# Expert products of a two-layer mixture of experts: weights as the stationary operand, from a staged copy

## Chip, cores and metric

The kernel runs on one core of a Trainium2 chip. The metric is the device time of one execution in microseconds, as the median of several runs. All tensors are float32, and the matrix products are float32 products. Engines are called PE (TensorE), DVE (VectorE), ACT (ScalarE), POOL (GpSimd) and SP (SyncE).

## What is computed

The input is 4 x 256 tokens of width 256. Two layers follow, each a mixing step and a mixture of experts, each with a layer norm ahead and a gate behind:

```python
x = x + tanh(g_xattn[0]) * L0_xattn(ctx, layernorm(x))     # a state-space scan with a context gate
x = x + tanh(g_ffn[0])   * L0_ffn(layernorm(x))            # 32 experts, top 6, hidden 176
x = x + tanh(g_xattn[1]) * L1_xattn(layernorm(x), ctx)     # one attention of width 256
x = x + tanh(g_ffn[1])   * L1_ffn(layernorm(x))            # 16 experts, top 2, hidden 128
```

In `L0_ffn` an expert is `max(x @ w1 + b1, 0) @ w2 + b2`, and a token's six experts are weighted by their renormed softmax; two shared experts are added. In `L1_ffn` an expert is `(silu(x @ Wg) * (x @ Wu)) @ Wd`, and one shared expert of the same form is added.

## The kernel before

One program is written out by hand, one block per engine, and the engines meet by semaphores that only count up. The order on each engine is the order of the code; there is no planner.

A mixture of experts goes through these stages.

- Routing. PE computes logits, DVE picks the top choices and gives each pair of token and expert a slot; experts fill tiles of 128 slots, 79 tiles in layer 0 and 31 in layer 1. Slots that no pair takes are padding. A sum of one-hot products on PE ("map" matmuls, one-hots made by DVE and some by ACT) gives `tok_of`, the token of each slot; padding slots come out as token 0, so they all read row 0 of the normed rows.
- Gathers. For every tile POOL issues one indirect DMA, which brings 128 rows of `xn_rows` (256 values and the token's weights) into a slot of a ring of 38 slots. It waits for the gather four before to land, and from tile 38 on for `hid_made` of the tile that held the slot.
- The tile loop, on PE, ACT and DVE at once. On PE, step t has: `rows_in(t+1)`, two transposes of the rows; `up(t)`, two matmuls with the transposed rows stationary and the expert's weights moving (N=176 in layer 0, N=256 in layer 1), so that the hidden values come out with the tokens on the partitions; `hidden_in(t-1)`, transposes of the hidden values that DVE copied from PSUM; `down(t-2)`, the second product. ACT copies the transposed rows (L1004), applies bias and ReLU to the transposed hidden values in layer 0 (L1013) or copies them in layer 1, where it also makes the gate's tanh (L1030). DVE takes the token's weight from the row (`wcol`, L1836), copies the hidden values, or multiplies them with the gate, and scales the product into `yt` (L1825). SP stores `yt` to `y_rows` and waits for that store (L649, L652).
- Combine. When the last tile that choice k of token block j needs is stored, POOL issues an indirect DMA which adds the 128 rows of `y_rows` into `xs[:, j]` (L798): 8 blocks times 6 choices in layer 0, 8 times 2 in layer 1. In layer 0 this runs beside the tile loop and the attention of layer 1, and DVE's `combine_step(j)` then waits for block j's six; in layer 1 it ends the kernel: SP stores block j when its two are in.

PE's code of a step reads so:

```python
for t in range(ly.tiles + 2):
    if t + 1 < ly.tiles:
        rows_in(t + 1)
    if t < ly.tiles:
        up(t, owners[t])
    ...
    if 1 <= t <= ly.tiles:
        hidden_in(t - 1)
    if t >= 2:
        down(t - 2, owners.pop(t - 2))
```

Of the kernel before, what the change touches and what calls it, by code (L numbers as in the profile page):

```python
# [115 lines left out]
class LoopSemaphores:  # L116


    def __init__(self, new):
# [5 lines left out]
        self.hid_made = new("hid_made")  # L125
        self.hidT_psum = new("hidT_psum")
# [15 lines left out]
        self.acc_in = [new(f"acc_in{j}") for j in range(8)]  # L142

# [42 lines left out]
class Layer:  # L186


    def __init__(self, i, done, slot_done, gathered, E, K, tiles, s, rows, y_rows, logits, cut, above, chosen, key,
                 row_i, tile_i, slot_i, tile_h, slot_f):  # L190
        self.i = i
        self.done = done
        self.slot_done = slot_done
        self.gathered = gathered
# [12 lines left out]
        self.tile_i = tile_i  # L207
        self.slot_i = slot_i
        self.tile_h = tile_h
        self.slot_f = slot_f  # L210


def flamingo_two_layer_kernel(nc, io, out):
# [26 lines left out]
    MAIN, MID, LATE = 26, 5, 7  # L240
    RING = MAIN + MID + LATE
    HELD = 19
    assert TILES1 <= MAIN + MID

    with ExitStack() as stack:
# [10 lines left out]
        xn_rows0 = nc.dram_tensor("xn_rows0", [T, DM + E0], F32, kind="Internal").ap()  # L256
        xn_rows1 = nc.dram_tensor("xn_rows1", [T, DM + E1], F32, kind="Internal").ap()
# [11 lines left out]
        count_i = sb("count_i", [P, NT], I32)  # L269
        drop = sb("drop", [P, P], BF16)  # L270
        tokid = sb("tokid", [P, NT])
# [109 lines left out]
        sb("xn_gap", [P, 3584], on=r3g)  # L381
# [5 lines left out]
        hold5 = sb("hold5", [P, 7680], on=r3)  # L387
# [52 lines left out]
        hid = sb("hid", [P, 2, DM], on=r3)  # L440
# [22 lines left out]
        for i, (E, K, tiles, H) in enumerate(((E0, K0, TILES0, H0), (E1, K1, TILES1, H1))):  # L463
            layers.append(Layer(
                i=i, done=(0, TILES0)[i], slot_done=[(0, (TILES0 - 1 - r) // R + 1)[i] for r in range(R)],
                gathered=(0, 16 * K0)[i], E=E, K=K, tiles=tiles, s=LayerSemaphores(semaphore, i),
# [16 lines left out]
        def ring_slot(ly, t):  # L483

            return ring[t % RING][:, 0:DM + ly.E]

        def expert(engine, ly, t):

            return nc.values_load(owner_i[0:1, t:t + 1], engines=(engine,), min_val=0, max_val=ly.E - 1,
                                  skip_runtime_bounds_check_because="VectorE clamped it to the experts")  # L490

# [21 lines left out]

        def map_slot(ly, j, k):
# [6 lines left out]
        def map_number(ly, j, k):  # L521

            return j * ly.K + k + 1
# [26 lines left out]
        N_CONSTS = 20  # L550

# [3 lines left out]
        def _(sp):  # L555
# [52 lines left out]
            fills = 0  # L608
# [6 lines left out]

            def store_normed(ly, j, src, stored):

                sp.wait_ge(norm.normed, moe_norm(ly, j))
                sp.dma_start(ly.rows[j * P:(j + 1) * P, 0:DM], src).then_inc(stored, 16)

            def store_weights(ly):

                sp.wait_ge(route.weights_made, ly.i + 1)
                sp.dma_start(ly.rows.rearrange("(j p) d -> p j d", p=P)[:, :, DM:], ly.above).then_inc(ly.s.xn_out, 16)
# [38 lines left out]
            for j in range(NT):  # L663
                sp.wait_ge(lp.acc_in[j], 16 * (K0 + K1))
# [4 lines left out]
        def _(pool):  # L669
# [25 lines left out]
            const(pool.iota(count_i[:], pattern=[[P, NT]], base=0, channel_multiplier=1))  # L695
            const(pool.tensor_copy(tokid[:], count_i[:]))
            const(pool.tensor_scalar(minus_tok[:], tokid[:], -1.0, None, ALU.mult))
# [46 lines left out]
            for ly in layers:  # L744
# [26 lines left out]
                else:  # L771
                    pool.wait_ge(ls.xn_out, 16 * (NT + 1))
                pool.wait_ge(ls.tok_made, 1)


                for t in range(ly.tiles):
                    if t == HELD:
                        pool.wait_ge(ls.based, NT)
                    if t >= R:
                        pool.wait_ge(lp.gathered[t % R], slot_count(ly, t, 0))  # L780
                    if t >= RING:
                        pool.wait_ge(lp.hid_made, ly.done + t - RING + 1)
# [6 lines left out]
                for k in range(ly.K):  # L789
                    for j in range(NT):  # L790
                        last = pool.value_load(last_i[0:1, j * 8 + k:j * 8 + k + 1], min_val=ly.done + 1,
                                               max_val=ly.done + ly.tiles)
                        if ly.gathered + k:
                            pool.wait_ge(lp.acc_in[j], ly.gathered + 16 * k)
                        else:
                            pool.wait_ge(ls.based, NT)
                        pool.wait_ge(lp.stored, last)
                        pool.indirect_dma_start(xs[:, j, :], None, ly.y_rows,  # L798
                                                bass.IndirectOffsetOnAxis(ap=ly.row_i[:, j, k:k + 1], axis=0),
                                                compute_op=ALU.add).then_inc(lp.acc_in[j], 16)  # L800

        @block.scalar
        def _(act):
# [130 lines left out]
            def act_choice(ly, n):  # L934
# [8 lines left out]
                act.activation(slot_hot[:, slot, :], slot_hot[:, slot, :], ACT.Relu, bias=tokid[:, j:j + 1],  # L943
                               scale=minus_tok[:, j:j + 1]).then_inc(a.act_hot_made, 1)

            for ly in layers:
# [59 lines left out]
                def hidden_out(t):  # L1006
                    e = expert(mybir.EngineType.Activation, ly, t) if ly.i == 0 else None
                    act.wait_ge(lp.hidT_psum, ly.done + t + 1)
                    if t >= 2:
                        act.wait_ge(lp.y_psum, ly.done + t - 1)  # L1010
                    if ly.i == 0:
                        for k in range(2):
                            act.activation(hidT[0:HH, t % 2, k], bank[0:HH, 4 + t % 2, k * P:(k + 1) * P], ACT.Relu,  # L1013
                                           bias=b1T[0:HH, k, bass.ds(e, 1)]).then_inc(lp.hidT_made, 1)
                    else:
                        act.copy(hidT[:, t % 2, 0], bank[:, 4 + t % 2, 0:P]).then_inc(lp.hidT_made, 2)

                if ly.i == 0:
                    act.wait_ge(a.hidT_ones, 1)
                    act.wait_ge(s.b1_made, 1)  # L1020
                    act.wait_ge(route.owner_ready, ly.i + 1)
                transpose_out(0)
                for t in range(ly.tiles):
                    if t + 1 < ly.tiles:
                        transpose_out(t + 1)
                    if ly.i == 1:
                        act.wait_ge(lp.h_psum, ly.done + t + 1)
                        if t >= 2:
                            act.wait_ge(lp.hid_made, ly.done + t - 1)
                        act.activation(gate_th[:, t % 2], bank[:, 2 + t % 2, 0:H1], ACT.Tanh,  # L1030
                                       scale=0.5).then_inc(lp.gate_made, 1)
                    if t >= 1:
                        hidden_out(t - 1)
                hidden_out(ly.tiles - 1)

        @block.tensor
        def _(pe):
# [207 lines left out]
            for ly in layers:  # L1245
# [74 lines left out]
                if ly.i == 0:  # L1320
                    shared_out(ly, 3)
                    for n in range(NSH * 2, 2 * NSH * 2):
                        for k in range(2):
                            hidden_half(n, k)
                for j in range(NT):
                    if ly.i == 0 and j == 5:
                        shared_out(ly, 4)
                    for k in range(ly.K):
                        n = map_number(ly, j, k)
                        if (j, k) in by_act[ly.i]:  # L1330
                            pe.wait_ge(ls.hot_made, hot_number(ly, j, 0))
                            pe.wait_ge(a.act_hot_made, 2 * by_act[ly.i].index((j, k)) + 2)
                        else:
                            pe.wait_ge(ls.hot_made, hot_number(ly, j, k))
                        pe.matmul(bank[:, 0, 0:ly.tiles], slot_hot[:, map_slot(ly, j, k), :],
                                  tile_hot[:, j, k, 0:ly.tiles],
                                  start=n == 1, stop=n == NT * ly.K).then_inc(ls.map_used, 1)
                    if ly.i == 1 and j >= 4:
# [15 lines left out]
                def rows_in(t):  # L1354
                    pe.wait_ge(lp.gathered[t % R], slot_count(ly, t, 1))
# [7 lines left out]
                def up(t, e):  # L1363
                    pe.wait_ge(lp.xgT_made, ly.done + t + 1)
                    if t >= 2:
                        pe.wait_ge(lp.hid_made, ly.done + t - 1)
                    for k in range(2):
                        if ly.i == 0:
# [501 lines left out]
```

## Time and profile before

| what | us |
|---|---|
| three runs, median (lowest to highest) | 616.43 (615.8 to 620.4) |
| the profiled execution, its own time | 614.91 |
| span in its trace, with a mean granted clock of 0.844 | 613.1 |
| PE busy / DVE / ACT / POOL | 433.2 / 336.8 / 236.6 / 313.6 |
| POOL's 64 accumulating DMAs (L798), busy | 98.7 |
| POOL's 81 plain gathers (L783), busy | 77.0 |

The times are those of the slowest (here the only) core. A busy time is summed over the span; the stages have different limits, so the rows below are taken stage by stage. By the windows and timelines, layer 0's routing ends at 208, its gathers start at 208.44, its tile loop runs to 415, attention to 431, the combine steps to 475, layer 1's routing to 496, its tile loop to 587, and the last accumulations and the output to 613.

### The profile page before, as it was taken

What the parts mean: (1) busy time and instruction counts of PE and PEld (TensorE: products, weight loads), DVE (VectorE), ACT (ScalarE), POOL (GpSimd) and SP (SyncE); (2) the same over time, 40 slices, a digit from 0 to 9 for tenths busy, and PEclk for the clock granted to TensorE, in tenths of its full rate; (3) what the DMA queues carried; (4) which work ended last, traced back from release to release, by engine and by line L of the source; (5) the groups of instructions that cost most, each with busy time, mean ns of one, the idle gap of its engine ahead of it and who ended that gap; (6) DMA issues with size and microseconds to landing.
All of it is one profiled execution on the core that took longest, in us unless ns stands there. A gap on an engine that the chain in (4) does not pass through costs nothing.

```text
span 613.1 us, 8719 instructions
## 1 busy us (share of the span) xinstructions
PE 433.2 (71%) x1933; PEld 294.6 (48%) x1933; DVE 336.8 (55%) x911; ACT 236.6 (39%) x585; POOL 313.6 (51%) x281
## 2 busy tenths in 40 slices
PE   4971767767999732069999999997587472189920
PEld 3420322323465521059999899983354151068810
DVE  3858999999987600024444344444444950046720
ACT  2393555547643410025555455555322210035400
POOL 4126767767610377724444686888200547600284
PEclk9965999989998885569999999999658776579975
DMA  7978899101010844425569986779921024532365
GB/s 213 198 151 158 261 340 339 54 1 35 0 35 2 232 120 125 119 69 151 145 144 130 130 160 126 143 139 208 297 70 35 1 61 123 97 67 78 98 127 111
DMA packets 82308, 78.05 MB, mean 127 GB/s; under 512 B 11070, under 2 KB 78744, under 8 KB 82264
## 3 DMA queue, kind: packets, MB, share of 16 engines
q1 hardware_dynamic: 67768, 53.17, 30.0%
q0 software_dynamic: 14496, 24.37, 23.1%
q8 instruction: 18, 0.29, 0.2%
q14 instruction: 26, 0.21, 0.1%
HBM read 45.34 MB, written 32.18 MB: 126 GB/s over the span
## 4 chain that ended last, share of the span: by engine, by line
PE 41%; DVE 10%; issue 9%; another core or an unknown queue 8%; POOL 3%; DMA 3%; ACT 2%; POOLq 1%; DVEq 0%; SPq 0%; ACTq 0%
PE bank L1369 7%; PE bank L1395 5%; PE bank L1396 5%; PE bank L1373 4%; PE bank L1359 4%; PE bank L1383 3%; PE bank L1216 2%; DMA y_rows<-yt 2%; POOL xs L798 2%; PE bank L1399 2%; PE bank L1239 2%; DVE slot_hot L1797 2%; DVE state L1540 1%; PE bank L1207 1%
## 5 line engine op out<-in xcount | busy, mean ns | idle before, releaser
L798 POOL DMA_INDIRECT xs<-y_rows,row_i x64 | 98.7, 1542 | 66.6 <-SPq L652 49.2
L783 POOL DMA_INDIRECT xg<-xn_rows,tok_of x81 | 77.0, 950 | 61.6 <-issue 36.3
L1825 DVE TENSOR_SCALAR yt<-bank,wcol 128x256 f32<-128x256 f32 x110 | 53.0, 482 | 82.0 <-PE bank L1396 36.1
L717 POOL TENSOR_TENSOR inflow<-du,b_sb 128x512 f32<-128x512 f32 x64 | 79.7, 1269 | 32.3 <-ACT b_sb L870 30.3
L1004 ACT COPY xgT<-bank 128x256 f32<-128x256 f32 x110 | 40.9, 372 | 97.5 <-PE bank L1359 50.2
L1013 ACT ACTIVATE hidT<-bank,b1T 88x128 f32<-88x128 f32 x158 | 48.8, 357 | 70.4 <-PE bank L1383 28.4
L1540 DVE TENSOR_TENSOR_SCAN state<-bank,inflow 128x512 f32<-128x512 f32 x64 | 74.7, 1204 | 2.2 <-POOL inflow L717 2.2
L1369 PE MATMUL bank<-w,xgT 128*128 x316 | 61.8, 319 | 15.8 <-issue 10.9
L1094 PE MATMUL bank<-prod,ident 128*128 128x512 f32 x128 | 63.2, 618 | 0.0
L1836 DVE COPY wcol<-xg 128x1 f32 x81 | 12.5, 154 | 85.5 <-remote 32.2
L874 ACT ACTIVATE bank<-delta,a_neg 128x510 f32<-128x510 f32 x64 | 44.0, 690 | 39.8 <-DVE state L1540 39.4
L1369 PEld LDWEIGHTS bank<-w,xgT 128*128 128x128 f32 x316 | 48.4, 193 | 16.9 <-issue 16.8
L1395 PE MATMUL bank<-w,hidT 88*128 x158 | 49.2, 393 | 9.7 <-ACT hidT L1013 5.9
L1396 PE MATMUL bank<-w,hidT 89*128 x158 | 48.6, 389 | 0.0
L1383 PE MATMUL bank<-ident,hid 128*88 128x128 f32 x158 | 31.0, 279 | 15.9 <-issue 9.7
L1373 PE MATMUL bank<-wgu,xgT 128*128 x124 | 34.6, 404 | 9.5 <-issue 6.2
L1548 DVE TENSOR_TENSOR prod<-state,bank 128x512 f32<-128x512 f32 x64 | 40.2, 667 | 0.0
L1359 PE MATMUL bank<-ident,xg 128*128 128x128 f32 x162 | 32.6, 284 | 3.5 <-DMA xg<-xn_rows,tok_of 1.9
L1088 PE MATMUL bank<-bcp,eye 128*128 128x512 bf16 x32 | 13.0, 407 | 29.2 <-DVE prod L1548 29.2
L1094 PEld LDWEIGHTS bank<-prod,ident 128*128 128x128 f32 x128 | 24.5, 199 | 18.8 <-issue 16.1
L1396 PEld LDWEIGHTS bank<-w,hidT 89*128 89x128 f32 x158 | 31.0, 196 | 4.6
L1395 PEld LDWEIGHTS bank<-w,hidT 88*128 88x128 f32 x158 | 24.5, 196 | 11.3 <-issue 11.2
(247 smaller groups left out, 733.6 us busy)
## 6 DMA issues: line engine op xcount, KB each, us to landing
y_rows<-yt SPq DMA_DIRECT2D x110, 128.0 KB
y_rows<-ctxT SPq DMA_DIRECT2D x26, 512.0 KB, 7.5
w<-in_L_ffn_rw SPq DMA_DIRECT2D x8, 1408.0 KB
wgu<-in_L_ffn_Wg SPq DMA_DIRECT2D x4, 512.0 KB
wgu<-in_L_ffn_Wu SPq DMA_DIRECT2D x4, 512.0 KB
wd<-in_L_ffn_Wd SPq DMA_DIRECT2D x2, 1024.0 KB
xn_rows<-xn SPq DMA_DIRECT2D x12, 128.0 KB, 1.7
xg<-xn_rows,tok_of POOLq DMA_INDIRECT x81
```

What stands on the lines that cost most here:

```text
L717: pool.tensor_tensor(inflow[:, slot, h], du[:, h, cols(p)], b_sb[:, slot], ALU.mult).then_inc(s.inflow_made, 1)
L783: pool.indirect_dma_start(ring_slot(ly, t), None, ly.rows, bass.IndirectOffsetOnAxis(ap=tok_of[:, t:t + 1], axis=0)).then_inc(lp.gathered[ ...
L798: pool.indirect_dma_start(xs[:, j, :], None, ly.y_rows, bass.IndirectOffsetOnAxis(ap=ly.row_i[:, j, k:k + 1], axis=0), compute_op=ALU.add) ...
L1094: pe.matmul(bank[:, Y_BANK[p][h]], ident[:], prod[:, slot, h], start=False, stop=stop).then_inc(s.y_summed, 1)
L1359: mm = pe.transpose(bank[:, t % 2, k * P:(k + 1) * P], ring_slot(ly, t)[:, k * P:(k + 1) * P], ident[:])
L1369: mm = pe.matmul(bank[:, 2 + t % 2, 0:H0], xgT[:, t % 2, k], w1[:, bass.ds(e, 1), k, :], start=k == 0, stop=k == 1)
L1373: mm = pe.matmul(bank[:, 2 + t % 2, 0:2 * H1], xgT[:, t % 2, k], w[:, bass.ds(e, 1), k, :], start=k == 0, stop=k == 1)
L1383: mm = pe.transpose(bank[0:HH, 4 + t % 2, k * P:(k + 1) * P], hid[:, t % 2, k * HH:(k + 1) * HH], ident[:])
L1395: pe.matmul(dst, hidT[0:HH, t % 2, 0], w2[0:HH, bass.ds(e, 1), 0, :], start=True, stop=False)
L1396: mm = pe.matmul(dst, hidT[0:HH + 1, t % 2, 1], w2[0:HH + 1, bass.ds(e, 1), 1, :], start=False, stop=True)
L1540: dve.tensor_tensor_scan(state[:, h], bank[:, DECAY_BANK[h]], inflow[:, slot, h], 0.0, ALU.mult, ALU.add).then_inc(s.scanned, 1)
L1825: dve.tensor_scalar(yt[:, t % R, :], bank[:, 6 + t % 2, 0:DM], wcol[:, t % 4:t % 4 + 1], None, ALU.mult).then_inc(lp.y_made, 1)
```

## The change

Five things change.

1. The first product of an expert has the weights as the stationary operand and the transposed rows as the moving one. It is four matmuls with N=128 (two halves of the hidden width, two of the contraction), and the hidden values come out transposed. `hidden_in` and the copy ahead of it go; ACT's ReLU (layer 0) reads the bank of up, and in layer 1 DVE writes the gated product to `hidT`. The weights of tile t+2's expert are copied to one of two buffers `staged_w` when tile t's up is done: by DVE in layer 0 (128x352), by ACT in layer 1 (128x512). In layer 0 down lags up by one tile in place of two.
2. The ring has 36 slots in layer 0 and 29 in layer 1, and a slot is freed by the copy of `wcol`.
3. A padding slot on partition p reads row p of 128 rows that lie ahead of the tokens' rows and are filled early by two more DMAs on SP.
4. In the map, the matmuls on ACT's one-hots come two blocks later, and the halves of the shared experts stand elsewhere between the map matmuls.
5. In the combine of layer 0, choices 0 to 3 stay accumulating DMAs, and choices 4 and 5 are plain gathers into ring slots that are free by then, which DVE adds: choice 4 ahead of the combine steps, choice 5 block by block in them. In layer 1 both choices are plain gathers, and DVE adds them behind the tile loop.

```diff
                 def up(t, e):
                     pe.wait_ge(lp.xgT_made, ly.done + t + 1)
-                    if t >= 2:
-                        pe.wait_ge(lp.hid_made, ly.done + t - 1)
-                    for k in range(2):
-                        if ly.i == 0:
-                            mm = pe.matmul(bank[:, 2 + t % 2, 0:H0], xgT[:, t % 2, k], w1[:, bass.ds(e, 1), k, :],
-                                           start=k == 0, stop=k == 1)
...
+                    pe.wait_ge(lp.staged, ly.done + t + 1)
+                    if t >= 4:
+                        pe.wait_ge(lp.hidT_made, 2 * (ly.done + t - 3))
+                    w = staged_w[:, t % 2]
+                    for m in range(2):
+                        for k in range(2):
+                            if ly.i == 0:
+                                dst, at = bank[0:HH, 2 + t % 4, m * P:(m + 1) * P], k * H0 + m * HH
+                            else:
+                                dst, at = bank[:, 2 + t % 4, m * P:(m + 1) * P], (2 * k + m) * H1
+                            mm = pe.matmul(dst, w[:, at:at + (HH, H1)[ly.i]], xgT[:, t % 2, k], start=k == 0, stop=k == 1)
                     mm.then_inc(lp.h_psum, 1)
...
+        def stage_weights(eng, copy, ly, t):
+
+            width = (2 * H0, 4 * H1)[ly.i]
+            w = (w1[:].rearrange("p e k h -> p e (k h)"), wgu[:].rearrange("p (e k) g i -> p e (k g i)", k=2))[ly.i]
+            e = expert(eng, ly, t)
+            copy(staged_w[:, t % 2, 0:width], w[:, bass.ds(e, 1), :]).then_inc(lp.staged, 1)
...
                     if t >= 4:
                         dve.wait_ge(lp.y_made, ly.done + t - 3)
...
+                    dve.tensor_copy(wcol[:, t % 4:t % 4 + 1], ring_slot(ly, t)[:, bass.ds(e + DM, 1)]
+                                    ).then_inc(lp.row_freed, 1)
+                    if ly.i == 0 and t + 2 < ly.tiles:
+                        stage_weights(mybir.EngineType.DVE, dve.tensor_copy, ly, t + 2)
...
+                    (hidden_out, gate_out)[ly.i](t)
+                    if ly.i == 1 and t + 2 < ly.tiles:
+                        stage_weights(mybir.EngineType.Activation, act.copy, ly, t + 2)
...
-                    if t >= RING:
-                        pool.wait_ge(lp.hid_made, ly.done + t - RING + 1)
+                    if t >= RINGS[ly.i]:
+                        pool.wait_ge(lp.row_freed, ly.done + t - RINGS[ly.i] + 1)
...
+                            t = choice_fetch(ly, j, k)
+                            if t == ly.tiles:
+                                pool.wait_ge(lp.row_freed, ly.done + ly.spare + (ly.K - ly.direct) * NT)
+                            pool.wait_ge(lp.gathered[t % R], fetch_count(ly, t, 0))
+                            pool.wait_ge(lp.stored, last)
+                            pool.indirect_dma_start(choice_slot(ly, j, k), None, ly.y_rows, rows
+                                                    ).then_inc(lp.gathered[t % R], 16)
...
+            def add_choice(ly, j, k):
+
+                t = choice_fetch(ly, j, k)
+                dve.wait_ge(lp.gathered[t % R], fetch_count(ly, t, 1))
...
+                dve.tensor_tensor(xs[:, j, :], xs[:, j, :], choice_slot(ly, j, k), ALU.add).then_inc(lp.added, 1)
...
+                if j < NT:
+                    add_choice(layers[0], j, K0 - 1)
                 if with_prev:
-                    dve.wait_ge(lp.acc_in[prev], 16 * K0)
+                    dve.wait_ge(lp.added, choices_added(layers[0], prev, K0 - 1))
...
+                    for k in range(DIRECT, K0 - 1):
+                        for j in range(NT):
+                            add_choice(layers[0], j, k)
                     for j in range(COMBINE_STEPS):
                         combine_step(j)
...
-                dve.tensor_copy(tok_of[:, 0:ly.tiles], bank[:, 0, 0:ly.tiles]).then_inc(ls.tok_made, 1)
+                dve.tensor_scalar(tok_of[:, 0:ly.tiles], bank[:, 0, 0:ly.tiles], tokid[:, 0:1], None,
+                                  ALU.max).then_inc(ls.tok_made, 1)
```

## Rows read from the trace of the kernel before

**Rows 1.** the chain that ended last, shares of the span by engine (the page)

```profile
PE 41%; DVE 10%; issue 9%; another core or an unknown queue 8%; POOL 3%; DMA 3%; ACT 2%; POOLq 1%; DVEq 0%; SPq 0%; ACTq 0%
```

**Rows 2.** windows: start:end, length, busy us (count) per engine, PEclk, DMA share, GB/s

```profile
208.40:267.50 59.10, 18.00 (x75) 12.65 (x73) 5.54 (x19) 3.71 (x11) 40.03 (x42) 0.63 0.46 124
330.00:350.00 20.00, 18.63 (x117) 16.56 (x116) 8.28 (x29) 9.54 (x30) 11.63 (x11) 1.00 1.00 128
350.00:410.00 60.00, 60.00 (x380) 54.28 (x379) 28.14 (x96) 31.02 (x95) 47.46 (x32) 1.00 0.72 142
496.00:541.00 45.00, 15.83 (x58) 10.03 (x56) 8.18 (x28) 4.50 (x16) 29.41 (x31) 0.65 0.48 99
```

**Rows 3.** timeline of PE in layer 0's loop: start us, us, instruction, count

```profile
277.40 0.38 PE L1359 MATMUL bank<-ident,xg 128*128 128x128 f32 x2
277.62 0.76 PE L1369 MATMUL bank<-w,xgT 128*128 x4
...
278.43 0.60 PE L1395 MATMUL bank<-w,hidT 88*128 x2
...
279.30 0.38 PE L1359 MATMUL bank<-ident,xg 128*128 128x128 f32 x2
```

**Rows 4.** timeline of PE in layer 1's loop

```profile
560.51 0.38 PE L1359 MATMUL bank<-ident,xg 128*128 128x128 f32 x2
560.73 1.03 PE L1373 MATMUL bank<-wgu,xgT 128*128 x4
...
561.70 0.60 PE L1399 MATMUL bank<-wd,hidT 128*128 x2
562.14 0.38 PE L1359 MATMUL bank<-ident,xg 128*128 128x128 f32 x2
```

**Rows 5.** timeline of PE in layer 0's routing

```profile
181.51 1.98 PE L1207 MATMUL bank<-router,xnT 128*128 128x32 f32 x16
```

**Rows 6.** timeline of PE, the last up product of layer 0

```profile
410.57 0.76 PE L1369 MATMUL bank<-w,xgT 128*128 x4
```

**Rows 7.** one line of DVE, min/median/max ns; then, from the page, wcol

```profile
L1575 DVE TENSOR_SCALAR xn<-xs,meanvar,rstd x20: 395/412/1030, 179.0 to 473.4; 128x256 f32<-128x256 f32 x20
...
L1836 DVE COPY wcol<-xg 128x1 f32 x81 | 12.5, 154 | 85.5 <-remote 32.2
```

**Rows 8.** timeline of DVE, the last product of layer 0

```profile
414.69 0.48 DVE L1825 TENSOR_SCALAR yt<-bank,wcol 128x256 f32<-128x256 f32 x1 [0.60 <-PE bank L1396]
```

**Rows 9.** timeline of POOL, the seventh gather of layer 0

```profile
216.25 0.95 POOL L783 DMA_INDIRECT xg<-xn_rows,tok_of  x1 [0.30 <-issue]
```

**Rows 10.** costliest groups (the page): busy us, mean ns, idle before and its releaser

```profile
L798 POOL DMA_INDIRECT xs<-y_rows,row_i x64 | 98.7, 1542 | 66.6 <-SPq L652 49.2
L783 POOL DMA_INDIRECT xg<-xn_rows,tok_of x81 | 77.0, 950 | 61.6 <-issue 36.3
```

**Rows 11.** timeline of DVE in the combine steps, idle before in brackets

```profile
433.18 0.16 DVE L1571 RECIPROCAL rstd<-std 128x1 f32<-128x1 f32 x1 [1.99 <-ACT std L917]
...
442.11 0.48 DVE L1689 SCALAR_TENSOR_TENSOR xs<-bank,gates,xs 128x256 f32<-128x256 f32 x1 [2.46 <-PE bank L1216]
```

**Rows 12.** groups of lines, ACT: L853, then 541 to 587

```profile
L853 ACT ACTIVATE exp_v<-exp_v x4: 629/630/630, 33.2 to 41.1; 128x512 f32<-128x512 f32 x4
...
L1004 ACT COPY xgT<-bank 128x256 f32<-128x256 f32 x25 | 9.3, 373 | 8.5 <-PE bank L1359 8.2 <-issue 0.3
...
L1030 ACT ACTIVATE gate_th<-bank 128x128 f32<-128x128 f32 x26 | 7.2, 277 | 14.9 <-PE bank L1373 13.4 <-issue 1.0 <-DVE hid L1844 0.5
```

**Rows 13.** timeline of POOL: 33rd accumulation of layer 0; first, last of layer 1

```profile
404.24 1.54 POOL L798 DMA_INDIRECT xs<-y_rows,row_i  x1 [0.30 <-SPq L652]
...
577.27 1.58 POOL L798 DMA_INDIRECT xs<-y_rows,row_i  x1 [42.27 <-SPq L652]
...
605.01 1.55 POOL L798 DMA_INDIRECT xs<-y_rows,row_i  x1 [0.31 <-issue]
```

**Rows 14.** timeline of DVE in the first burst of gathers

```profile
226.99 0.15 DVE L1836 COPY wcol<-xg 128x1 f32 x1 [9.49 <-remote]
```

More of the change, by code:

```diff
@@ L124, in __init__ @@
         self.half_made = new("half_made")
-        self.hid_made = new("hid_made")
-        self.hidT_psum = new("hidT_psum")
+        self.row_freed = new("row_freed")
+        self.staged = new("staged")
         self.hidT_made = new("hidT_made")
@@ L142, in __init__ @@
         self.acc_in = [new(f"acc_in{j}") for j in range(8)]
+        self.added = new("added")
 class AttentionSemaphores:
@@ L186, with __init__ @@
 class Layer:
-    def __init__(self, i, done, slot_done, gathered, E, K, tiles, s, rows, y_rows, logits, cut, above, chosen, key,
+    def __init__(self, i, done, slot_done, fetch_done, direct, spare, E, K, tiles, s, rows, y_rows, logits, cut, above, chosen, key,
                  row_i, tile_i, slot_i, tile_h, slot_f):
@@ L512, in flamingo_two_layer_kernel @@
         by_dve = [[(j, k) for j in range(NT) for k in range(ly.K) if (j, k) not in by_act[ly.i]] for ly in layers]
+        MAP_LAG = 2
+        map_order = []
+        for ly in layers:
+            order = []
+            for j in range(NT + MAP_LAG):
+                order += [x for x in by_dve[ly.i] if x[0] == j]
+                order += [x for x in by_act[ly.i] if x[0] == j - MAP_LAG]
+            map_order.append(order)
         def map_slot(ly, j, k):
@@ L607, in _ @@
             sp.wait_ge(s.ctxT_made, 2)
-            fills = 0
+            for rows in (xn_rows0, xn_rows1):
+                sp.dma_start(rows[0:P, :], flat(ctxT, rows.shape[1])).then_inc(lp.filled, 16)
+            fills = 2
             for rows in (y_rows0, y_rows1):
@@ L1021, in _ @@
                     act.wait_ge(route.owner_ready, ly.i + 1)
+                if ly.i == 1:
+                    act.wait_ge(a.wgu_in, 160)
+                    act.wait_ge(route.owner_ready, 2)
+                    for t in range(2):
+                        stage_weights(mybir.EngineType.Activation, act.copy, ly, t)
                 transpose_out(0)
@@ L1413, in _ @@
                 owners = {0: expert(PE, ly, 0)}
-                for t in range(ly.tiles + 2):
+                lag = (1, 2)[ly.i]
+                for t in range(ly.tiles + lag):
                     if t + 1 < ly.tiles:
@@ L1819, in _ @@
                 dve.wait_ge(route.owner_ready, ly.i + 1)
+                if ly.i == 0:
+                    dve.wait_ge(s.w1_in, 64)
+                    for t in range(2):
+                        stage_weights(mybir.EngineType.DVE, dve.tensor_copy, ly, t)
                 def y_out(t):
+                    dve.wait_ge(lp.row_freed, ly.done + t + 1)
                     dve.wait_ge(lp.y_psum, ly.done + t + 1)
@@ L1852 @@
+                    if t >= 1 + ly.i:
+                        y_out(t - 1 - ly.i)
+                for t in range(ly.tiles - 1 - ly.i, ly.tiles):
+                    y_out(t)
+            for k in range(K1):
+                for j in range(NT):
+                    add_choice(layers[1], j, k)
 _OUT = ((4, 256, 256), "float32")
```

196 lines of the change are left out of this document (97 added, 99 removed).

## Prediction

> **What bounds the kernel now.** I read the list of cores first (one core, granted clock 0.844), then the chain that ended last [rows 1], then a table of windows by stage [rows 2], then the timelines of PE, POOL and DVE where a stage's bound changes. The chain gives PE 41% of the span, DVE 10%, and 8% to "another core or an unknown queue", which on one core means a wait the profile can't place. The windows say where. From 350 to 410 the expert loop of layer 0 has PE full (60.00 of 60 us, clock 1.00), and the timeline shows the same at 277 [rows 3], so there a tile costs what PE's instructions cost. The stretches before both loops are different: from 208.4 to 267.5 PE is busy for 18.0 of 59.1 us and from 496 to 541 for 15.8 of 45, while POOL issues gathers (42 and 31) back to back. In 330 to 350 PE drops to 18.63 of 20 at a DMA share of 1.00. Layer 1's loop goes by PE too [rows 4]. What ends the kernel, POOL's accumulating DMAs, comes with its term below.
>
> The steady tile of layer 0 [rows 3]: from one transpose group to the next 279.30 - 277.40 = 1.90 us, which is 0.22 (two row transposes) + 0.81 (up, four records with N=176, and two hidden transposes) + 0.87 (down, four records, N=256). In layer 1 [rows 4]: 562.14 - 560.51 = 1.63, that is 0.22 + 0.97 (up and the hidden transpose) + 0.44 (down). The starts matter, not the durations, since the matmuls are pipelined.
>
> **The change part by part.** I sum against the profiled run, 614.91 us (span 613.1, 1.8 around it); the median of the three runs, 616.43, is 1.5 above that, so 1.5 is added at the end.
>
> *Up with the weights stationary, layer 0.* The 0.81 goes; up becomes four matmuls (two halves of H, two of the contraction), eight records with 128 moving columns, in place of four with 176 and two transposes. The nearest row for a record of 128 columns is the row transpose, 0.22 for two, so 0.11 [rows 3]; the floor of a weight load with a short matmul is (1.98 - 0.27)/15 = 0.114 with 0.27 for the last one's own length [rows 5]. Eight are 0.88 to 0.91. The period becomes 0.22 + 0.88 + 0.87 = 1.97: PE does more, not less, since the moved columns go from 4 x 176 + 2 x 128 = 960 to 8 x 128 = 1024. At +0.07 for 75 tiles (from 268 to the last up at 410.57 [rows 6], at 1.90), +5.2 (at 0.107 a record 3.4, at 0.114 7.5). The hidden copy on DVE goes and a staging copy of 128x352 comes, for tile t+2 right after tile t's up. The trace has no such copy; its nearest row, a 128x256 from SBUF to SBUF, takes 412 ns with 395 and 1030 as ends [rows 7], so by size I take 0.5. DVE then has 0.15 + 0.5 + 0.48 per tile (first and third terms from [rows 7, 8]) under a period of 1.97 and a slack of two tiles: nothing, as long as the copy stays under 1.3. ACT's ReLU reads the bank after up instead of after the transposes; its work per tile is unchanged, and down(t-1) stands behind all of up(t), 0.88, which covers it. What now waits for "staged" on PE is up(t), and behind it down(t-1).
>
> *Drain.* Down lags up by one tile in place of two. The last up starts at 410.57 and the last product leaves DVE at 414.69 + 0.48 [rows 6, 8], 4.6 us. After: up 0.88, two ReLU and hops 0.9, down 0.87, hop and copy 0.65: 3.3. So -1.3.
>
> *Ring and padding.* Two slots fewer: POOL issues 42 gathers in a row, 38 slots and four freed [rows 2], at a pitch of 1.25 (0.95 and 0.30 of issue) [rows 9], to about 261, and then stands until DVE frees slots; with 36 slots the row ends two gathers earlier. That is -2.5, if PE recovers when POOL stops, as it does in both bursts; 0 if it does not depend on POOL. Padding slots read rows of their own: the window 330 to 350, where fully padded tiles read one row 128 times, loses 1.37 us of PE [rows 2], so -1.4 (0 if DMA stays full). Two more fills on SP stand ahead of nothing that is due; the wait on them at the first gather has long been met.
>
> *Map order, staging ahead of the loops.* Two copies in front of each loop lie under the first gather's landing: 0, or +1 if not hidden; the one-hot reorder 0 within 0.5, as PE there waits for the last one-hot anyway.
>
> *Combine of layer 0.* 32 accumulating DMAs stay, 16 become plain gathers at 1.25 in place of 1.84 [rows 10], which takes POOL off earlier (its new wait, for the ring slots of tiles up to 60, is met long before 404), but the stage starts from attention and gains nothing from that. Eight adds on DVE come ahead of the first combine step and one with it. The trace shows no 128x256 add of two SBUF operands there; rows of that size take 0.41 to 0.48 [rows 7, 8], nine are 3.7 to 4.3. Part of it is covered by the 1.99 us that DVE waits for ACT's first std [rows 11], so 2.2 to 4.3; I take +3.0. The other seven adds fall into DVE's waits for PE in the steps (2.46 each [rows 11]): nothing while gathers are there in time.
>
> *Layer 1's loop.* 0.97 becomes 0.88 and the period 0.22 + 0.88 + 0.43 = 1.53, if ACT keeps up: transposed rows 0.37, gate 0.28, and the new staging copy of 128x512, whose nearest row takes 0.63 [rows 12]: 1.28, and between them waits and a load of the expert's number that no row prices. So ACT is about level with PE, and the gain per tile between 0.1 and 0. POOL's first step of the tail needs about the 22nd tile, so 22 x 0.1 = 2.2 less to 0; -1.5.
>
> *Tail.* The first accumulation starts at 577.27, the last at 605.01 [rows 13], 15 pitches of 1.85. As gathers: 15 x 1.25 = 18.8 in place of 27.7, -9.0; the last one's own issue is 0.6 shorter [rows 10] and an add of 0.42 and a hop follow it. Behind the last y copies (DVE, 587) eight adds are ready and the rest follow the gathers. -8.8 (-9.6 to -7).
>
> Sum: +5.2 - 1.3 - 2.5 - 1.4 + 3.0 - 1.5 - 8.8 = -7.3, so 607.6 for the profiled run and 609.1 as a median. All low ends give 603.5 and all high ends 618.4, before the 1.5; they don't fall together, and I take 605 to 615.
>
> **A rule against it.** In the rows, DVE's 128x1 copy from SBUF to SBUF holds 154 ns as a mean over 81, though POOL is issuing DMAs in half or more of that time [rows 7, 10]; but a 128x256 operation reached 1030 against 412 [rows 7], so something can hold DVE. The Trainium skill, "SBUF — State Buffer", section "SBUF: two separate sides", says that DVE's copies in a two-port mode, fp32 copies within SBUF among them, and GpSimd hold one pair of ports exclusively, and that a DMA issued from GpSimd starves behind such a copy. The 154 ns speak against a lock for the length of an instruction. By the rows the staging copy adds nothing; by the rule the sum would be that of the third rival below.
>
> **The rivals.** *The gathers of product rows slow the other engines (slower).* In the burst of layer 0, about from the seventh gather (216.25 [rows 9]) on, PE's results arrive late: DVE's copy at 226.99 has waited 9.49 for "remote" [rows 14], and by 268, some 7 us after POOL pauses, it is over; the burst of layer 1 has the same empty PE [rows 2]. Accumulations at 1.84 run under a full PE without it: 350 to 410 holds 32 POOL DMAs [rows 2]. What I can't tell is whether the pitch of 1.25 does it, or the rows that are read. The change makes two new bursts of 16 plain gathers. The first begins where the 33rd accumulation stands, 404.24 [rows 13]; from its seventh, 411.7, the last tile and the attention stage would hang until POOL stops at 424 and 0 to 7 us more, where now it goes on at once: +10 to +15, the last tile's work and a first hand-over still getting through. The second, 577 to 597, would hold the last tiles' copies until 599 to 603, and 16 adds of 0.42 (6.7) then follow, to 606 to 610 where the sum has 597 + 3 of landing + 0.4: +5 to +9. It decides from the seventh gather in a row. Both: 607.6 + 15 to 24 and 1.5 for the median, 624 to 633, about 627; the first alone 619 to 624, the second alone 614 to 618.
>
> *The bursts no longer slow PE (much faster).* If the single row that all padding reads is what clogs them, own rows for padding free PE from 217 on: the loop would follow the gathers' pace and up to 30 us of the 59 and 20 of the 45 [rows 2] come back: 560 to 590. Against it: PE keeps full in the steady loop, where padding is read from the same row.
>
> *Staging is not hidden (no change).* If POOL's DMA issue holds the staging copy, DVE would need up to 0.15 + 1.03 + 0.5 + 0.48 = 2.2 a tile, +0.2 over 37 tiles beside accumulations, +7; or ACT, at 1.65 to 1.7 a tile in layer 1, costs 2 in place of gaining 1.5. Then the tail's gain is eaten: 612 to 617. That the up product doesn't save PE time is no rival any more: it is in the sum.
>
> **How the numbers follow.** A measurement of this kernel tells about 1% from no change, so the bounds are 610.3 and 622.6. Sum as worked out 0.52 (of which 0.33 under 610.3), slowed by the new gathers 0.26 (0.22 above 622.6), bursts freed 0.08, staging not hidden 0.14 (0.02 under, 0.01 above). Faster 0.43, same 0.34, slower 0.23. Forecast 609. The sum's own range is 605 to 615; to hold 8 in 10, it reaches into the slow rival to 626 and on the other side to 600, leaving the freed bursts and the upper part of the slow rival, about 2 in 10, out.
>
> **What would show it.** Right: PE's transposes in layer 0 every 1.97 us and in layer 1 every 1.53 to 1.6; DVE's staging copy at 0.5 with no wait of PE for it; POOL's tail steps 1.25 apart, the last starting about 594 to 596 of a span of 606; the windows 208 to 265 and 496 to 540 as empty as now. Wrong: "remote" waits after 410 or after 585 (the new bursts), PE busy in the stretch 217 to 260 (bursts freed), PE waiting for DVE's or ACT's staging. The weakest terms are the nine adds and the burst's end, where I carry over a dependence that I can't explain.

## The result, and the profile after

The changed kernel takes 637.36 us (median of 10 runs, 628.41 to 640.25) against 614.83 (10 runs, 610.5 to 620.4): a ratio of 1.0323, 95% interval [1.0263, 1.0382]. This ratio compares the means of the fast runs alone, those within 1.5% of the fastest (634.5 us over six runs to 614.7 over nine), which is why it is below the quotient of the two medians, and the profiled execution of the changed kernel, at 638.9 us with a span of 636.9 and a granted clock of 0.823, is one of the slow ones. The kernel is slower by 3%, where 609 was forecast, and lies above the range's end of 626.

The windows of the changed kernel, in the columns of [rows 2]:

```profile
208.00:260.00 52.00, 13.46 (x68) 10.36 (x66) 5.40 (x16) 3.35 (x10) 35.48 (x38) 0.65 0.42 119
270.00:330.00 60.00, 60.00 (x429) 55.12 (x428) 28.32 (x91) 30.35 (x92) 29.14 (x31) 1.00 0.47 143
330.00:350.00 20.00, 20.00 (x146) 18.43 (x145) 9.74 (x31) 9.94 (x31) 13.06 (x11) 1.00 0.54 138
404.00:420.00 16.00, 4.27 (x28) 3.31 (x27) 1.39 (x5) 1.61 (x5) 10.97 (x13) 0.72 0.40 119
450.00:495.00 45.00, 35.49 (x92) 22.02 (x92) 19.85 (x74) 9.03 (x29) 0.00 (x0) 0.50 0.06 21
520.00:565.00 45.00, 14.83 (x76) 11.34 (x74) 6.58 (x23) 5.59 (x14) 29.44 (x31) 0.65 0.35 99
605.00:625.00 20.00, 7.07 (x30) 5.29 (x29) 3.29 (x12) 2.92 (x8) 12.70 (x14) 0.69 0.38 114
```

The two old empty stretches are there as before (first and sixth line). Two new ones stand at 404 to 420 and 605 to 625, each under a burst of POOL's DMAs. The dip at 330 to 350 [rows 2] is gone, with a DMA share of 0.54 for 1.00.

The tile loops themselves, PE's timeline, layer 0 and then layer 1 (beside [rows 3, 4]):

```profile
298.55 0.38 PE L1418 MATMUL bank<-ident,xg 128*128 128x128 f32 x2
298.76 1.03 PE L1434 MATMUL bank<-xgT,staged_w 128*88 128x128 f32 x8
299.64 0.60 PE L1443 MATMUL bank<-w,hidT 88*128 x2
...
300.50 0.38 PE L1418 MATMUL bank<-ident,xg_mid 128*128 128x128 f32 x2
...
585.71 0.38 PE L1418 MATMUL bank<-ident,xg 128*128 128x128 f32 x2
585.93 1.06 PE L1434 MATMUL bank<-xgT,staged_w 128*128 128x128 f32 x8
586.82 0.60 PE L1447 MATMUL bank<-wd,hidT 128*128 x2
587.25 0.38 PE L1418 MATMUL bank<-ident,xg 128*128 128x128 f32 x2
```

The trace shows a float32 product as two records and a transpose as one, so up has eight records for its four matmuls. The up product is 299.64 - 298.76 = 0.88, the period of layer 0 1.95 (forecast 1.97), of layer 1 1.54 (forecast 1.53). The staging copies and the adds, by line (min/median/max ns):

```profile
L503 DVE COPY staged_w<-w x79: 343/344/599, 213.7 to 419.6; 128x352 f32 x79
...
L503 ACT COPY staged_w<-wgu x31: 613/618/619, 521.9 to 617.9; 128x512 f32 x31
...
L1748 DVE TENSOR_TENSOR xs<-xs,xg x32: 410/416/419, 446.2 to 633.3; 128x256 f32<-128x256 f32 x32
```

And the first new burst, the timeline of all engines:

```profile
400.62 1.16 POOL L852 DMA_INDIRECT xg<-y_rows,row_i  x1 [0.30 <-issue]
...
404.62 0.95 POOL L852 DMA_INDIRECT xg<-y_rows,row_i  x1 [0.30 <-issue]
...
409.62 1.11 PE L1434 MATMUL bank<-xgT,staged_w 128*88 128x128 f32 x8 [1.82 <-issue]
...
419.17 0.62 ACT L1065 ACTIVATE hidT<-bank,b1T 88x128 f32<-88x128 f32 x2 [9.60 <-remote]
419.19 0.15 DVE L1908 COPY wcol<-xg 128x1 f32 x1 [12.27 <-remote]
...
427.92 0.48 DVE L1894 TENSOR_SCALAR yt<-bank,wcol 128x256 f32<-128x256 f32 x1 [1.22 <-PE bank L1444]
```

POOL issues the first gather of product rows at 400.62. From the fourth on PE falls behind: ACT and DVE, which both wait for an up product, start together at 419.17, after waits of 9.6 and 12.3 us that the profile can only call "remote". The matmuls' rows show when they were issued, not when they were done. Two engines that start at the same late moment could mean that PE finished late, or that the signal of its end came late. The old burst of layer 0, in the same trace, tells the two apart, since there groups of four, two and eight records follow one another:

```profile
227.12 1.21 PE L1443 MATMUL bank<-w,hidT 88*128 x2 [7.72 <-issue]
...
228.13 1.06 PE L1444 MATMUL bank<-w,hidT 89*128 x2
...
228.98 0.63 PE L1418 MATMUL bank<-ident,xg 128*128 128x128 f32 x2
...
234.77 0.48 DVE L1894 TENSOR_SCALAR yt<-bank,wcol 128x256 f32<-128x256 f32 x1 [7.44 <-remote]
...
239.60 0.37 ACT L1057 COPY xgT<-bank 128x256 f32<-128x256 f32 x1 [12.62 <-remote]
...
240.03 2.01 PE L1434 MATMUL bank<-xgT,staged_w 128*88 128x128 f32 x8 [10.41 <-issue]
...
259.29 0.62 ACT L1065 ACTIVATE hidT<-bank,b1T 88x128 f32<-88x128 f32 x2 [19.31 <-remote]
```

The four records of down, issued from 227.12 on, are followed by DVE 7.65 us later; the two transposes behind them by ACT another 4.83 us later; the eight records of the next up by ACT after 19.26 us. The delay grows with the number of records, 1.9 to 2.4 us for each, so it is PE that works slowly and not a signal that is late by a fixed time. In the new burst the eight records took 9.55 us, 1.2 each.

The last product leaves DVE at 428.40, 13.2 us later than [rows 8] gives for the kernel before.

The tail, POOL's first and last product gather of layer 1 and DVE's adds:

```profile
601.94 0.94 POOL L852 DMA_INDIRECT xg<-y_rows,row_i  x1 [41.89 <-DVE wcol L1908]
...
623.09 0.95 POOL L852 DMA_INDIRECT xg<-y_rows,row_i  x1 [0.30 <-issue]
...
628.22 5.45 DVE L1748 TENSOR_TENSOR xs<-xs,xg 128x256 f32<-128x256 f32 x16
```

The last gather is issued 21 us after the first (27.7 before [rows 13]), but all 16 adds stand behind the last products, which come at 628: the tail from its first DMA to the end is 35.0 us where it was 35.8.

Stage marks, all read from the timelines of DVE and POOL (us; the last column from the page):

| kernel | last product of layer 0 | first `rstd` of the combine | first gather of layer 1 | first DMA of the tail | span |
|---|---|---|---|---|---|
| before | 415.17 | 433.18 | 496.45 | 577.27 | 613.1 |
| after | 428.40 | 450.58 | 521.44 | 601.94 | 636.9 |
| e1, accumulating | 412.68 | 430.41 | 499.08 | 580.01 | 615.9 |
| e10, the same kernel as e1 | 413.44 | 431.38 | 494.74 | 575.48 | 611.4 |
| e8, product gathers spread | 413.50 | 433.05 | 503.90 | 584.63 | 616.6 |
| e2, all gathers spread | 373.91 | 412.20 | 475.96 | 531.48 | 563.6 |
| e4, before with gathers spread | 377.72 | 416.12 | 479.40 | 533.59 | 569.5 |
| e7, two in flight | 372.29 | 442.29 | 512.91 | 570.78 | 608.3 |
| e9, spread where PE works | 370.35 | 411.01 | 474.43 | 528.13 | 557.4 |

Between the spans of before and after lie 23.8 us: +13.2 to the last product, +4.2 to the combine (1.5 by e8 for the adds, and 2.6 in attention, for whose first 5 us PE ran at half clock), +7.6 from the first `rstd` to the first gather of layer 1, -0.3 in layer 1's loop, -0.9 in the tail. The 7.6 goes with the granted clock: PE has 0.50 in all of 450 to 495, while before it had 0.50 from 433 to 455 and 0.80 from 455 to 475. That stretch takes 63.1 to 63.8 us in before, e2, e4, e6, e9 and e10 and 70.6 to 70.9 in after, e5, e7 and e8. In e1, which is the same kernel as e10, it takes 68.7 where e10 has 63.4, so two executions of one kernel can differ here by 5 us. Whether the 7.6 belongs to the change is not shown, and it is counted apart.

### The profile page after: what moved, and what is told of

Read it like the earlier page. It is cut to its first block, busy times and chain, and to the rows that moved or that the text cites. A ratio compares the mean times of both kernels' runs of the same rounds, so it can differ in the third digit from the quotient of the medians.

```text
span 636.9 us, 9165 instructions
## 1 busy us (share of the span) xinstructions
PE 450.3 (71%) x2184; PEld 313.8 (49%) x2184; DVE 350.7 (55%) x943; ACT 248.2 (39%) x585; POOL 296.0 (46%) x281
## 4 chain that ended last, share of the span: by engine, by line
PE 45%; another core or an unknown queue 13%; DVE 10%; issue 7%; ACT 3%; POOL 1%; DMA 1%; ACTq 0%; DVEq 0%; POOLq 0%
PE bank L1434 15%; PE bank L1443 5%; PE bank L1444 5%; PE bank L1418 4%; PE bank L1272 3%; PE bank L1447 2%; PE bank L1263 2%; PE bank L1295 1%; DVE state L1587 1%; PE bank L1254 1%; DVE slot_hot L1860 1%; PE bank L1280 1%; DVE prod L1595 1%; PE bank L1150 1%
## 5 line engine op out<-in xcount | busy, mean ns | idle before, releaser
L1434 PE MATMUL bank<-xgT,staged_w 128*88 128x128 f32 (+1 forms) x880 | 123.3, 286 | 53.0 <-issue 48.7
L1434 PEld LDWEIGHTS bank<-xgT,staged_w 128*88 128x88 f32 (+1 forms) x880 | 109.5, 176 | 57.2 <-issue 51.4
L827 POOL DMA_INDIRECT xg<-xn_rows,tok_of x81 | 77.4, 956 | 63.8 <-issue 41.1
L852 POOL DMA_INDIRECT xg<-y_rows,row_i x32 | 30.7, 958 | 56.6 <-DVE wcol L1908 41.9
L1908 DVE COPY wcol<-xg 128x1 f32 x81 | 12.3, 152 | 78.0 <-remote 48.1
L844 POOL DMA_INDIRECT xs<-y_rows,row_i x32 | 49.4, 1545 | 9.8 <-issue 8.9
L503 DVE COPY staged_w<-w 128x352 f32 x79 | 28.4, 360 | 33.9 <-issue 33.7
L1904 DVE SCALAR_TENSOR_TENSOR hid<-gate_th,bank 128x128 f32<-128x128 f32 x31 | 8.9, 288 | 63.0 <-ACT gate_th L1072 42.3
L794 POOL TENSOR_TENSOR sh_tanh<-sh_tanh,sh_gate 128x512 f32<-128x512 f32 x2 | 2.5, 1265 | 80.1 <-ACT sh_tanh L1031 80.1
```

Source lines behind the costliest of these rows:

```text
L827: pool.indirect_dma_start(ring_slot(ly, t), None, ly.rows, bass.IndirectOffsetOnAxis(ap=tok_of[:, t:t + 1], axis=0)).then_inc(lp.gathered[ ...
L844: pool.indirect_dma_start(xs[:, j, :], None, ly.y_rows, rows, compute_op=ALU.add).then_inc(lp.acc_in[j], 16)
L1434: mm = pe.matmul(dst, w[:, at:at + (HH, H1)[ly.i]], xgT[:, t % 2, k], start=k == 0, stop=k == 1)
```

## The experiments

**e1: the combine by accumulating DMAs again.** The changed kernel without its fifth part.

```diff
-    DIRECT = 4
+    DIRECT = 6
...
-                direct=(DIRECT, 0)[i], spare=(SPARE0, 2)[i], E=E, K=K, tiles=tiles, s=LayerSemaphores(semaphore, i),
+                direct=(DIRECT, K1)[i], spare=(SPARE0, 2)[i], E=E, K=K, tiles=tiles, s=LayerSemaphores(semaphore, i),
...
-                if j < NT:
-                    add_choice(layers[0], j, K0 - 1)
                 if with_prev:
-                    dve.wait_ge(lp.added, choices_added(layers[0], prev, K0 - 1))
+                    dve.wait_ge(lp.acc_in[prev], 16 * K0)
...
-            for k in range(K1):
-                for j in range(NT):
-                    add_choice(layers[1], j, k)
```

> The changed kernel with all combine steps as accumulating DMAs again (48 and 16), and no adds on DVE. Theory, the new bursts of 16 plain gathers slow PE: the end of layer 0's loop comes back from 428 to about 415, attention takes 15.5 us again, DVE's nine adds go (3 us), and the tail is the old one, so 611 to 619. Rival, the longer product and its staging cost the time: the loop ends late as well, 630 or more.

Measured: 614.03 us, ratio to before 1.0008 [0.9977, 1.004]. The last product of layer 0 leaves DVE like this:

```profile
412.20 0.48 DVE L1892 TENSOR_SCALAR yt<-bank,wcol 128x256 f32<-128x256 f32 x1 [0.66 <-PE bank L1444]
```

So all that is lost is lost by the combine's part, and the other four parts together change nothing that can be told. The same kernel was run a second time (e10; in spite of its label nothing is spread in it):

> The changed kernel with all combine steps as accumulating DMAs, timed again beside the run above on the same chip: 612 to 616, as the first time; nothing in it depends on the pitch of product gathers.

613.68 us, ratio 0.9952 [0.9906, 0.9999].

**e8: the product gathers spread.** A multiply on POOL, whose result nobody reads, ahead of each gather of product rows alone.

```diff
+        def pace(pool):
+            for _ in range(1):
+                if pace_n[0]:
+                    pool.wait_ge(paced, pace_n[0])
+                pool.tensor_tensor(pace_buf[:, 0:128], ident[:, 0:128], ident[:, 0:128], ALU.mult).then_inc(paced, 1)
+                pace_n[0] += 1
...
+                            pace(pool)
                             pool.indirect_dma_start(choice_slot(ly, j, k), None, ly.y_rows, rows
                                                     ).then_inc(lp.gathered[t % R], 16)
```

> The changed kernel with the multiply of 128 columns ahead of the gathers of product rows alone, the gathers of the tiles as they are. If the two new bursts are what made the change slower, this is the sum that was forecast plus the fillers (some 2 us in layer 0, 5 in the tail): 609 to 617. If something else of the change costs the time, 630 to 640.

Measured: 618.5 us (613.96 to 619.24), ratio to before 1.0003 [0.9963, 1.0042], where the changed kernel has 1.0323, and this with more work on POOL. The gathers are 1.56 apart, and the last product is on time again:

```profile
413.02 0.48 DVE L1905 TENSOR_SCALAR yt<-bank,wcol 128x256 f32<-128x256 f32 x1 [0.66 <-PE bank L1455]
```

```profile
584.63 0.97 POOL L863 DMA_INDIRECT xg<-y_rows,row_i  x1 [0.25 <-issue]
...
586.19 0.97 POOL L863 DMA_INDIRECT xg<-y_rows,row_i  x1 [0.16 <-issue]
```

The same gathers, rows and adds, 0.3 us further apart, give back 14.9 us at the last product: it is their spacing, not the adds or the waits. The time is a little above the 617 expected; in its profile the combine again ran at half clock (70.9 us from the first `rstd` to layer 1's first gather).

**e2: all plain gathers spread, and e4: the kernel before with its gathers spread.**

```diff
+                    pace(pool)
                     pool.indirect_dma_start(ring_slot(ly, t), None, ly.rows,
...
```

In e2 the same call stands ahead of the product gathers as well, as in e8; the kernel before has no plain product gathers.

> The changed kernel with a POOL multiply of 128x128 (about 0.4 us, result unused) ahead of every plain gather, so that the gathers come about 1.75 us apart in place of 1.25. Theory, the pitch is what slows PE: PE is full from about 216 and from about 530 on, waits named remote go, 40 us come back ahead of layer 0's loop and 25 ahead of layer 1's, part of the first given up again to POOL's longer queue: 560 to 595. Rival, the rows or the DMA traffic slow PE: nothing comes back and POOL's bursts last longer, 640 to 655.

> The kernel before with the multiply ahead of its gathers and nothing else changed. Theory, the pitch: the empty stretches of PE from 217 and from 505 go; layer 1 gains 25 to 35, layer 0 little, since POOL's 79 gathers and 48 accumulations then end at about 440: 575 to 595. Rival, not the pitch: 615 to 630.

Measured: e2 566.76 us, ratio 0.9224 [0.9198, 0.925]; e4 570.15, ratio 0.9279 [0.9251, 0.9307]. e4 is faster than its 575 to 595. The two times, taken beside the same runs of the kernel before, differ by 0.6%: with the gathers spread, the rest of the change brings no more than that. The pitch came out as 1.57, not 1.75, since the multiply takes 0.41 and the idle time ahead of a gather falls from 0.30 to 0.16. Windows of e2, and then of e4, in the middle of what was layer 0's empty stretch:

```profile
230.00:250.00 20.00, 20.00 (x144) 18.22 (x142) 9.83 (x28) 9.45 (x29) 17.86 (x26) 1.00 0.54 160
```

```profile
230.00:250.00 20.00, 20.00 (x123) 17.49 (x122) 8.39 (x29) 9.63 (x31) 17.72 (x27) 1.00 0.64 159
```

PE is full where it was empty, and no engine waits for "remote" for more than 1.2 us. In e2 the loop of layer 0 ends at 373.9. Not all of that arrives: attention is over by 391.4, but the combine's first `rstd` comes at 412.2, because POOL's queue (79 gathers, 32 accumulations, 16 gathers) now ends later than PE's. Layer 1 from its first gather to the tail takes 55.5 us for 80.5.

**e5, e6: shorter fillers.** The multiply has 1 column and 64 columns in place of 128.

> The changed kernel with a multiply of one column (about 0.1 us) ahead of every plain gather; its wait stands in the 0.3 us that POOL lost to issue anyway, so the gathers should stay about 1.25 to 1.35 us apart. Theory A, the pitch of the gathers slows PE: remote waits and the empty stretches stay, 625 to 640. Theory B, an instruction of POOL's own between two gathers is what helps, whatever the pitch: 560 to 575.

> The same with 64 columns, a pitch of about 1.4. Theory A with a limit between 1.25 and 1.57: either still slow (620 to 640) or freed, and then faster than with 1.57 by the shorter POOL queue (16 gathers and more by 0.15), 555 to 567; a time in between says that PE is slowed in proportion. Theory B: 555 to 567.

Measured: e5 637.96 us, ratio 1.0341 [1.0237, 1.0444]; e6 598.98, ratio 0.9709 [0.9594, 0.9824]. e6 lies between the two ranges, which its expectation had read as a slowing by degrees. The same window as above, of the changed kernel, of e5 and of e6:

```profile
230.00:250.00 20.00, 2.01 (x8) 1.65 (x8) 0.48 (x1) 0.37 (x1) 15.17 (x16) 0.50 0.44 125
```

```profile
230.00:250.00 20.00, 5.53 (x19) 3.71 (x18) 1.53 (x4) 1.36 (x4) 17.45 (x31) 0.50 0.43 120
```

```profile
230.00:250.00 20.00, 15.18 (x71) 12.19 (x72) 5.31 (x16) 5.30 (x17) 17.66 (x28) 0.83 0.48 136
```

And POOL's gathers, of e5 and of e6:

```profile
222.54 0.98 POOL L838 DMA_INDIRECT xg<-xn_rows,tok_of  x1 [0.15 <-POOL pace_buf L718]
...
223.90 0.98 POOL L838 DMA_INDIRECT xg<-xn_rows,tok_of  x1 [0.15 <-issue]
```

```profile
222.34 0.99 POOL L838 DMA_INDIRECT xg<-xn_rows,tok_of  x1 [0.16 <-issue]
...
223.83 0.99 POOL L838 DMA_INDIRECT xg<-xn_rows,tok_of  x1 [0.16 <-issue]
```

With gathers 1.25, 1.36, about 1.47 and 1.57 us apart PE issues 8, 19, 71 and 144 matmuls in those 20 us. An instruction of POOL's own between two gathers does not help as such (theory B falls with e5); PE is slowed by degrees, and steeply, between 1.25 and 1.57. One more run, e3, with a memset as the filler and a pitch of about 1.5 in mind, gave no time; e6 asks the same.

**e7: two gathers in flight in place of four.**

```diff
+                    if t >= 2:
+                        pool.wait_ge(lp.gathered[(t - 2) % R], fetch_count(ly, t - 2, 1))
                     pool.indirect_dma_start(ring_slot(ly, t), None, ly.rows,
...
```

The product gathers get the same wait.

> The changed kernel with no extra instruction; POOL waits before each plain gather until the one two before has landed, in place of four before. Theory C, the gathers in flight are what slows PE: freed, 555 to 580. Theory A gives the same if the wait spreads the gathers to 1.5 us or more, and 625 to 640 if they stay at 1.25.

Measured: 610.24 us, ratio 0.9891 [0.9793, 0.999], a gain of about 1% that is hardly clear of noise, and outside both of the expected ranges. PE is freed without any filler:

```profile
230.00:250.00 20.00, 20.00 (x146) 18.43 (x145) 9.53 (x31) 10.09 (x31) 9.36 (x11) 1.00 0.50 146
```

The window has 11 gathers, so 1.8 us for one. Layer 0's loop ends at 372.3, as in e2. But the gathers go on to 361.2 (332.1 in e2) and the first `rstd` waits until 442.3 for the accumulations and product gathers behind them: the gain is spent in POOL's queue. Since the wait also spread the gathers, this run doesn't tell the number in flight from the pitch.

**e11: small gathers between the tiles' gathers.** Same 128 indices, rows of 128 and 64 bytes, into a buffer that nobody reads.

```diff
...
+            w = (32, 16)[ly.i]
...
+            pool.indirect_dma_start(pace_buf[:, pace_n[0] % 4 * 32:pace_n[0] % 4 * 32 + w], None, small,
+                                    bass.IndirectOffsetOnAxis(ap=tok_of[:, t:t + 1], axis=0)
+                                    ).then_inc(paced4[pace_n[0] % 4], 16)
...
```

> The changed kernel with a small plain gather (the same 128 indices, rows of 128 bytes in layer 0 and 64 in layer 1, into a buffer that nobody reads) ahead of each tile's gather. POOL issues DMAs 1.25 us apart as before, but a tile's gather comes every 2.5 us and the bytes per us are little over half. If the number of rows gathered per us slows PE, the stretch from 230 to 270 stays empty (PE busy under 10 of 40 us). If the bytes, or the tile gathers' own pitch, do it, PE takes each tile as it comes, 0.79 busy or more (32 of 40 us). The time itself goes up either way by POOL's longer queue, to 640 or more.

Measured: 784.51 us in a single run, and the stretch stays empty (PE 2.01 of 20, then 2.50 of the next 20):

```profile
230.00:250.00 20.00, 2.01 (x8) 1.65 (x8) 0.48 (x1) 0.37 (x1) 15.13 (x17) 0.50 0.28 72
250.00:270.00 20.00, 2.50 (x6) 1.63 (x6) 0.50 (x2) 0.62 (x2) 15.12 (x17) 0.50 0.25 66
```

The bytes fell from 125 to 72 GB/s, a tile's gather comes every 2.5 us, and PE is as slow as ever. So neither the bytes nor the pitch of the tiles' own gathers decides, but the number of gathers (or of rows, 128 each) in a microsecond.

**e9: spread only where PE has work.** As e2, with choice 4 of layer 0 and choice 1 of layer 1 back to back.

```diff
...
+                            if k != (K0 - 2, K1 - 1)[ly.i]:
+                                pace(pool)
...
```

> As the run with the multiply of 128 columns ahead of all plain gathers, but without it ahead of choice 4 of layer 0 and choice 1 of layer 1. Theory: those gathers come when PE has nothing to do (attention was done at 390.5 and the first gather came at 393; layer 1's loop ended at about 542 and choice 1 began at 544), so their pitch of 1.25 harms nothing and each burst is 2.5 us shorter: 560 to 564. Rival: the slowness outlives the burst or hits the last tiles, 567 to 575.

Measured: 560.69 us, ratio to before 0.9117 [0.9053, 0.9182], the fastest here. The last gathers come at 1.25 again, with PE done, and DVE adds them as they land:

```profile
548.13 0.95 POOL L865 DMA_INDIRECT xg<-y_rows,row_i  x1 [0.30 <-issue]
549.38 0.95 POOL L865 DMA_INDIRECT xg<-y_rows,row_i  x1 [0.30 <-issue]
```

```profile
551.88 0.43 DVE L1761 TENSOR_TENSOR xs<-xs,xg 128x256 f32<-128x256 f32 x1 [0.98 <-DMA xg<-y_rows,row_i]
553.11 0.43 DVE L1761 TENSOR_TENSOR xs<-xs,xg 128x256 f32<-128x256 f32 x1 [0.80 <-DMA xg<-y_rows,row_i]
```

## Why the prediction was wrong

The step that failed is the choice among the rivals: the sum was taken as likeliest (0.52), in which 16 plain gathers in a row harm no other engine, over the rival that the new bursts slow PE (0.26). In the sum's terms, the combine of layer 0 (+3.0) and the tail (-8.8) had nothing for PE in a burst: the burst put 14.9 us on the last product of layer 0, and the tail came out at -0.9. The rival is what happened: e8 shows it by spreading the same gathers, e1 by removing them. The two readings that the prediction could not tell apart, the pitch of 1.25 or the rows read, are told apart by e2, e5, e6 and e11: it is how often gathers come, and [rows 9] against the accumulations at 1.84 [rows 10] had shown both sides of it. The number of gathers in flight is not told apart from their pitch (e7).

- The rival's own sizes were close. At the last product of layer 0 the burst cost 428.40 - 413.50 = 14.9 us (10 to 15 said), and attention ran 2.6 longer on top, its first 5 us at half clock. In the tail 35.0 us stand against some 27 in the sum: +8 (5 to 9 said). It began earlier than said, with the fourth gather and not the seventh. Its 624 to 633 still fell short of 637.36; the profiled execution has the combine's 7.6 us at half clock on top, which no term had.
- Layer 0's up product: right, 0.88 us and a period of 1.95. Together with the drain, the shorter ring and the padding rows the sum had 0.0 for the end of layer 0's loop; e1, e8 and e10 give -1.7 to -2.5.
- Padding rows of their own: the dip is gone, as said. No run has this part alone; in e4, which keeps the one row and spreads the gathers, PE still loses 1.15 us from 330 to 340 and 1.44 from 340 to 350. That they free the bursts (the second rival, 0.08): wrong, the stretch from 208 to 260 is as empty as it was.
- Staging not hidden (the third rival): wrong. The copy takes 344 ns, less than the 0.5 assumed, and PE doesn't wait for it. The rule of the Trainium skill that was weighed ("SBUF — State Buffer", "SBUF: two separate sides": an exclusive lock between GpSimd and such DVE copies) does not show: the median of the 79 copies is 344 ns and the longest took 599 beside POOL's DMAs, and the accumulations take 1545 ns as against 1542 [rows 10].
- The nine adds: 416 ns each as said; the way from the last product to the first `rstd` is 19.55 us in e8 and 18.01 before, so +1.5 in place of +3.0. The low end of that term, 2.2, should have been 3.7 - 1.99 = 1.7.
- Layer 1's loop: the period is right, but from the first gather to the tail nothing came (80.5 for 80.8). In the burst PE advances by so many records, and a tile has 12 records in place of 9; that would use up the gain, but it was not tried by itself. With PE freed the gain does not come either (55.5 in e2, 54.2 in e4); there 31 gathers at 1.57 alone take 49 us.
- The tail: right as soon as PE is not slowed. In e8 it is 32.0 us, and its last gather starts 23.9 after the first, 5.1 more than the 18.8 of the sum; without these it is 26.9. In e9 it is 29.3, with 21.3, which is 2.5 more; without these 26.8. Against 35.8 that is -8.9 and -9.0 (said: -8.8).

## What to carry to other kernels

An indirect gather on POOL is not free for an engine that shares nothing with it in the program: where PE is empty and its results come late under a run of gathers, spread the gathers until PE is full again, and no further, since POOL's queue is the next bound (e2 and e7 both free PE; one gains 8%, the other about 1%). A wait that the profile calls "remote" on one core is a number to explain before the next change, not a row to skip: it stood in the kernel before, where PE was empty for 41 and 29 us of two stretches [rows 2], and a change that adds more of its cause pays for it again. Replacing slower DMAs by faster ones can lose where the slowness was what kept them apart.

## What the runs showed of the hardware

PE, running float32 matmuls, keeps its full rate beside indirect DMAs of 128 rows that come 1.57 us apart (82 rows per us) or, accumulating, 1.84 us apart (70 per us), and falls to a few per cent at 1.25 us (102 per us), with steps between. It does so at 72 GB/s as at 125, also when every other gather goes to a buffer that no one reads (e11). During such a burst most of DVE's and ACT's instructions keep their lengths (0.15, 0.48 and 0.37 us), only PE's results are late. A record that takes 0.11 us in the loop took 1.2 us in the new burst (eight from 409.62 to 419.17), 2.4 in the old one (eight from 240.03 to 259.29) and 2.8 in e11 (eight from 238.61 to 260.67), so the same pitch of 1.25 does not fix one figure. The Trainium skill ("SBUF — State Buffer", "SBUF: two separate sides") says that PE never waits on another engine at its ports and that a DMA cannot slow a compute instruction; these runs don't show whether the place of this slowness is a port, but they show PE slowed by DMAs that POOL issues. What in the chip does it stays open.
